# An unrolled attention and feed-forward program, with q and k as two float32r parts

### Which function is being tuned?

```python
def reference(...):
    x = x + layernorm(attention(layernorm(x)))
    x = x + layernorm(ffn(layernorm(x)))
    return x

def attention(x):                          # 16 heads of 8 elements
    q, k, v = split(x @ W_qkv + b_qkv)
    energy = einsum('bqhe,bkhe->bqhk', q, k)
    attn = softmax(energy) / sqrt(128)
    return einsum('bihv,bvhd->bihd', attn, v).reshape(B, N, E) @ W_out + b_out

def ffn(x):                                # W_exp 128 x 512, W_con 512 x 128
    h = butterfly(x @ W_exp + b_exp, up_weights, 512)      # nine stages of 2 x 2 mixes
    h = butterfly(gelu(h + up_bias), down_weights, 512)
    return h @ W_con + b_con + down_bias
```

### What does the change do?

The loops are unrolled. Only batch 0 is prepared ahead of the attention; the layer norms, q, k, v of batches 1 to 3 and the feed-forward of each finished block of 512 tokens are put into single steps of the attention, between the matmuls, and take turns in the same three PSUM banks. q and k are two float32r parts: a product is a matmul over 32 rows (4 pairs of parts x 8), and the two heads of a pair lie in rows 0 to 31 and 64 to 95. LEAD is 13 instead of 12. The attention sums go to the block's input within SBUF. The normalizing passes are on GpSimd; GELU is one 128 x 2048 instruction for each block, between exponentials.

```diff
-PARTS = 3
+PARTS = 2
-LEAD = 12
+LEAD = 13
+FRONT = {3: ("un", 0), 5: ("un", 1), 7: ("at", 0), 8: ("y", 0), 21: ("x1", 0), 22: ("h", 0), 23: ("h", 1),
+         24: ("h", 2), 25: ("h", 3), 29: ("z", 0), 30: ("z", 1), 31: ("z", 2)}
+PREP = {9: ("xt", 0), 10: ("xt", 1), 13: ("qk", 0), 14: ("qk", 1), 15: ("qk", 2), 16: ("qk", 3),
+        17: ("v", 0), 18: ("v", 1)}
...
-        qx = sb("qx", [P, 2, 2, HG, QH], BF16)
-        kx = sb("kx", [P, 2, HG, N], BF16)
+        qx = sb("qx", [P, NG, 2, QH], FP32R)
+        kx = sb("kx", [P, NG, 2, N], FP32R)
...
+            def max_pair(c, k):
...
+                for side in range(2):
+                    bank_read(ring.before("max", c, k, side))
+                for side in range(2):
+                    nc.tensor.matmul(ps[:, ring.bank("max", c, k, side), :],
+                                     sides(qx, SROWS, side)[:, g, j, t * P:(t + 1) * P],
+                                     sides(kx, SROWS, side)[:, g, j, k * 512:(k + 1) * 512],
+                                     start=True, stop=True).then_inc(max_scores, 1)
...
+            for s in range(TOTAL):
+                score_pair(s, 0)
+                if s + LEAD < TOTAL:
+                    max_pair(s + LEAD, 0)
+                if s > 0:
+                    weigh_v(s - 1)
+                score_pair(s, 1)
+                if s + LEAD < TOTAL:
+                    max_pair(s + LEAD, 1)
+                what = beside(s)
+                if what is not None:
+                    fill_beside(*what)
+            weigh_v(TOTAL - 1)
+            for what in LAST:
+                fill_beside(*what)
...
+            def gelu(t):
+                act.wait_ge(beside_by_act, ring.done["h", t, HC - 1])
+                nc.scalar.activation(hb[:, :, :], hb[:, :, :], ACT.Gelu).then_inc(gelu_done, 1)
```

More of the change, by code:

```diff
@@ L9 @@
 FP32 = mybir.dt.float32
-BF16 = mybir.dt.bfloat16
+FP32R = mybir.dt.float32r
 ALU = mybir.AluOpType
@@ new lines, with __init__, add, bank @@
+LAST = [("z", BLOCKS - 2, 3), ("un", BLOCKS - 1, 0), ("un", BLOCKS - 1, 1), ("at", BLOCKS - 1, 0),
+        ("y", BLOCKS - 1, 0), ("x1", BLOCKS - 1, 0)] + [("h", BLOCKS - 1, c) for c in range(HC)] + [
+        ("z", BLOCKS - 1, tt) for tt in range(BT)]
+class Ring:
+    def __init__(self):
+        self.place, self.full, self.done, self.owner = {}, {}, {}, []
+        self.counts = {"max": 0, "dve": 0, "act": 0, "qk": 4, "v": 2, "beside": 0}
+    def add(self, kind, *key):
+        n = len(self.owner)
+        by = READER.get(kind, "act")
+        self.counts[by] += 1
+        self.place[(kind, *key)] = n
+        self.done[(kind, *key)] = self.counts[by]
+        if kind != "max":
+            self.counts["beside"] += 1
+            self.full[(kind, *key)] = self.counts["beside"]
+        self.owner.append((by, self.counts[by]))
+    def bank(self, *key):
+        return ROT[self.place[key] % len(ROT)]
+    def before(self, *key):
+        n = self.place[key] - len(ROT)
+        return self.owner[n] if n >= 0 else None
@@ new lines, in count_ring, with pair @@
+def count_ring():
+    ring = Ring()
+    def pair(c, k):
+        for side in range(2):
+            ring.add("max", c, k, side)
+    for c in range(LEAD):
+        pair(c, 0)
+        pair(c, 1)
+        if c == STEPS + 1:
+            ring.add("m", 0, 0)
+    for s in range(TOTAL):
+        if s + LEAD < TOTAL:
+            pair(s + LEAD, 0)
+            pair(s + LEAD, 1)
+        what = beside(s)
+        if what is not None:
+            ring.add(*what)
+    for what in LAST:
+        ring.add(*what)
+    return ring
@@ L372, in _, with store_k @@
-            with sp.Fori(1, B) as bt:
-                for half in range(2):
-                    store_res(bt, half)
-            for half in range(2):
-                sp.wait_ge(res_stored[half], 16 * B)
+            def store_k(b, g0, g1, done):
+                for i in range(PARTS):
+                    sp.wait_ge(part1_ready if i == 0 else part2_ready, PIECES * b + 2)
+                    sp.dma_start(k_dram[b, g0:g1, :, i].rearrange("g s e j t -> (g s) (e j) t"),
+                                 qkp[g0 * 32:g1 * 32, 1, i, :].bitcast(FP32)).then_inc(done, 16)
@@ new lines, in store_q @@
+            def store_q(b, half, g0, g1, done):
+                for i in range(PARTS):
+                    sp.wait_ge(part1_ready if i == 0 else part2_ready, PIECES * b + 3 + half)
+                    for r in range(PARTS):
+                        sp.dma_start(q_dram[b, half, g0:g1, :, i, r].rearrange("g s e j t -> (g s) (e j) t"),
+                                     qkp[g0 * 32:g1 * 32, 0, i, half * QH:(half + 1) * QH].bitcast(FP32)
+                                     ).then_inc(done, 16)
@@ new lines, in _ @@
+            store_k(0, 0, 1, first_k)
+            sp.wait_ge(first_k, KST)
+            load_k(0, 0)
+            store_k(0, 1, NG, k_stored)
+            store_q(0, 0, 1, NG, q_stored[0])
+            load_unit(1)
+            load_unit(2)
+            load_unit(3)
+            load_m_rows(0)
+            store_q(0, 1, 0, NG, q_stored[1])
+            for u in range(UNITS):
+                if u >= 1:
+                    if u + 3 < UNITS:
+                        sp.wait_ge(exp_scores, 2 * STEPS * u)
+                        load_unit(u + 3)
+                    move_o(u - 1)
+                if u + 1 < UNITS:
+                    load_m_rows(u + 1)
+                b = u // (2 * NG) + 1
+                if u % (2 * NG) == 2 and b < B:
+                    store_k(b, 0, NG, k_stored)
+                    store_q(b, 0, 0, NG, q_stored[0])
+                    store_q(b, 1, 0, NG, q_stored[1])
+                if u % NG == 1 and u // NG >= 2:
+                    store_res(u // NG - 2)
@@ new lines, in batch_xn @@
+            def batch_xn(b):
+                pool.wait_ge(rstd_ready, b + 1)
+                if b == 1:
+                    pool.wait_ge(xt_mm0, 2)
+                else:
+                    pool.wait_ge(beside_mm, ring.full["xt", b - 1, 1])
+                for t in range(KT):
+                    last = nc.gpsimd.tensor_scalar(xn[:, t, :], x_all[:, b * KT + t, :], mv[:, b, t, 0:1],
+                                                   rstd[:, b, t:t + 1], ALU.subtract, ALU.mult)
+                last.then_inc(xn_ready, 1)
@@ new lines, in _ @@
+            pool.wait_ge(consts_ready, 5)
+            for side in range(2):
+                r = side * HALF + PROD
+                nc.gpsimd.memset(qx[r:r + 1, :, :, :].rearrange("p g j t -> p (g j t)").bitcast(FP32),
+                                 0.0).then_inc(zeros_ready, 1)
+                pool.wait_ge(zeros_ready, side + 1)
+                if side == 0:
+                    batch_rstd(0)
+                    pool.wait_ge(rstd_ready, 1)
+            nc.gpsimd.memset(vst[:, :, :, :, :, :].rearrange("p s t g h c -> p (s t g h c)"),
+                             math.sqrt(E)).then_inc(vones_ready, 1)
@@ L428, in _ @@
+            for b in range(1, B):
+                batch_rstd(b)
+            batch_xn(1)
             steps = [0]
@@ new lines, in add_y @@
+            def add_y(t):
+                pool.wait_ge(mv_y, t + 1)
+                scale(0)
+                for tt in range(BT):
+                    last = nc.gpsimd.tensor_scalar(yb[:, tt, :], yb[:, tt, :], mv3[:, 0, tt, 0:1],
+                                                   rs3[:, 0, tt:tt + 1], ALU.subtract, ALU.mult)
+                last.then_inc(y_normed, 1)
+                pool.wait_ge(y_normed, t + 1)
+                nc.gpsimd.tensor_tensor(x_all[:, t * BT:(t + 1) * BT, :], x_all[:, t * BT:(t + 1) * BT, :],
+                                        yb[:, :, :], ALU.add).then_inc(x1_ready, 1)
@@ new lines, in norm_x1, with add_z @@
+            def norm_x1(t):
+                pool.wait_ge(mv_x1, t + 1)
+                scale(1)
+                if t > 0:
+                    pool.wait_ge(beside_mm, ring.full["x1", t - 1, 0])
+                for tt in range(BT):
+                    last = nc.gpsimd.tensor_scalar(x1n[:, tt, :], x_all[:, t * BT + tt, :], mv3[:, 1, tt, 0:1],
+                                                   rs3[:, 1, tt:tt + 1], ALU.subtract, ALU.mult)
+                last.then_inc(x1n_ready, 1)
+            def add_z(t):
+                pool.wait_ge(mv_z, t + 1)
+                scale(2)
+                for tt in range(BT):
+                    last = nc.gpsimd.tensor_scalar(y2[:, tt, :], y2[:, tt, :], mv3[:, 2, tt, 0:1],
+                                                   rs3[:, 2, tt:tt + 1], ALU.subtract, ALU.mult)
+                last.then_inc(z_normed, 1)
+                pool.wait_ge(z_normed, t + 1)
+                nc.gpsimd.tensor_tensor(x_all[:, t * BT:(t + 1) * BT, :], x_all[:, t * BT:(t + 1) * BT, :],
+                                        y2[:, :, :], ALU.add).then_inc(res_ready, 1)
@@ L526, in _ @@
+            batch_xn(2)
+            for t in range(BLOCKS):
+                if t > 0:
```

(233 more changed lines are left out.)

997 lines of the change are left out of this document (334 added, 663 removed).

### What did one profiled run look like?

The page is one execution under the profiler, slowest core; times in us unless marked ns, Lnnn a source line. Parts: engine busy times, 40 slices in busy tenths (PEclk is TensorE's granted clock), DMA queues, the critical chain, the costliest instruction groups (busy, mean ns, idle before and its releaser), DMA issues.

```text
span 1038.5 us, 16682 instructions
## 1 busy us (share of the span) xinstructions
PE 909.4 (88%) x4804; PEld 301.8 (29%) x4804; DVE 773.2 (74%) x1646; ACT 595.8 (57%) x689; POOL 211.9 (20%) x217
## 2 busy tenths in 40 slices
PE   4628279879999999999899989898989999999996
PEld 2411022212222222222222222222222222234874
DVE  6629357858788888787878878787878787866673
ACT  2530045537566666566656666666656565677674
POOL 3637999930000000000000000000000000002564
PEclk9865578879999999998989998989999999999998
DMA  4334421410101101010101010101010102000111
GB/s 123 117 126 158 150 69 65 132 46 22 37 26 35 38 19 52 6 54 3 54 3 54 3 54 3 54 3 54 3 54 3 54 3 66 16 5 30 53 34 42
DMA packets 36913, 50.02 MB, mean 48 GB/s; under 512 B 5139, under 2 KB 27924, under 8 KB 35734
## 3 DMA queue, kind: packets, MB, share of 16 engines
q1 hardware_dynamic: 33330, 39.60, 12.6%
q0 software_dynamic: 2592, 9.44, 2.7%
q10 hardware_dynamic: 964, 0.66, 0.3%
HBM read 36.18 MB, written 13.11 MB: 47 GB/s over the span
## 4 chain that ended last, share of the span: by engine, by line
PE 58%; DMA 17%; SPq 12%; DVE 5%; issue 3%; POOL 2%; ACT 2%; POOLq 0%; DVEq 0%; ACTq 0%
PE ps L997 18%; PE ps L969 18%; PE ps L983 16%; DMA kx<-k_parts 12%; SPq L264 7%; DMA k_parts<-qkp 4%; SPq L335 2%; SPq L267 2%; DVE mx L761 2%; PE ps L1118 2%; PE ps L1112 2%; DMA qx<-mrow 1%; PE ps L1072 1%; POOL qkp L424 1%; POOL rstd L401 0%
## 5 line engine op out<-in xcount | busy, mean ns | idle before, releaser
L761 DVE TENSOR_REDUCE mx<-ps 128x1 f32<-128x512 f32 x1024 | 650.1, 684 | 182.1 <-PE ps L969 180.6
L596 ACT ACTIVATE pr<-ps 128x1024 f32<-128x1024 f32 x512 | 498.4, 1022 | 356.2 <-PE ps L983 356.2
L969 PE MATMUL ps<-kx,qx 72*128 72x512 bf16 x1024 | 375.2, 409 | 66.2 <-DMA kx<-k_parts 58.2
L983 PE MATMUL ps<-qx,kx 75*128 75x512 bf16 x1024 | 316.9, 393 | 24.9 <-DMA qx<-mrow 24.2
L997 PE MATMUL ps<-pr,vg 128*9 128x512 f32 x2048 | 284.8, 630 | 0.0
L969 PEld LDWEIGHTS ps<-kx,qx 72*128 72x128 bf16 x1024 | 82.0, 99 | 397.2 <-DVE mx L761 249.7
L483 POOL TENSOR_TENSOR ve<-mv,eps_c 128x8 f32<-128x8 f32 (+1 forms) x17 | 3.5, 206 | 735.2 <-DVE mv L833 728.9
L983 PEld LDWEIGHTS ps<-qx,kx 75*128 75x128 bf16 x1024 | 99.9, 101 | 145.9 <-DMA qx<-mrow 25.0
L997 PEld LDWEIGHTS ps<-pr,vg 128*9 128x9 f32 x2048 | 30.5, 88 | 110.2 <-issue 98.6
L1118 PE MATMUL ps<-wdn,qkf 128*128 128x128 f32 x256 | 32.6, 278 | 0.8 <-ACT qkf L618 0.8
L1118 PEld LDWEIGHTS ps<-wdn,qkf 128*128 128x128 f32 x256 | 30.1, 192 | 2.5 <-ACT qkf L618 2.0
(11 more groups left out here) (100 smaller groups left out, 410.2 us busy)
## 6 DMA issues: line engine op xcount, KB each, us to landing
qx<-q_parts SPq DMA_DIRECT2D x96, 96.0 KB
kx<-k_parts SPq DMA_DIRECT2D x48, 192.0 KB
wst<-L_ffn_up_weights POOLq DMA_DIRECT2D x9, 512.0 KB, 7.1
wst<-L_ffn_down_weights POOLq DMA_DIRECT2D x9, 512.0 KB, 4.1
q_parts<-qkp SPq DMA_DIRECT2D x12, 256.0 KB
k_parts<-qkp SPq DMA_DIRECT2D x12, 256.0 KB
v_ones<-vst SPq DMA_DIRECT2D x4, 576.0 KB
vg<-v_ones SPq DMA_DIRECT2D x16, 144.0 KB, 6.4
```

The source lines that it names most:

```text
L596: nc.scalar.activation(pr[:, n % 4, :, :], ps[:, 2 + 2 * j:4 + 2 * j, :], ACT.Exp).then_inc(exp_done, 1)
L761: nc.vector.tensor_reduce(mx[:, u % 2, col, k % 2:k % 2 + 1], ps[:, ROT[n % 3], :], AX.X, ALU.max).then_inc(max_read, 1)
L969: nc.tensor.matmul(ps[:, ROT[n % 3], :], qx[0:PROD, slot, qhalf, h, qt * P:(qt + 1) * P], kx[0:PROD, slot, h, half * 512:(half + 1) * 512] ...
L983: last = nc.tensor.matmul(ps[:, 2 + 2 * j + h, :], kx[0:ROWS, slot, 2 * j + h, kt * P:(kt + 1) * P], qx[0:ROWS, slot, half, 2 * j + h, :], ...
```

### How long did it take before?

| quantity | value |
|---|---|
| median of three runs | 1036.47 us (1032.97 to 1037.69) |
| profiled execution: its span | 1038.5 us |
| TensorE matmul busy | 909.4 us, 88% of the span |
| VectorE busy | 773.2 us, 74% |
| ScalarE busy | 595.8 us, 57% |
| GpSimd busy | 211.9 us, 20% |
| chain that ended last, largest shares | TensorE 58%, DMA 17%, SyncE's queue 12% |

### Did it help?

The kernel now needs 29.1% more time.

| | before | changed kernel |
|---|---|---|
| median | 1034.9 us (1032.97 to 1037.69, 4 runs) | 1344.78 us (1328.22 to 1372.12, 4 runs) |
| ratio | | 1.291, 95% interval 1.280 to 1.302 |
| span of the profiled execution | 1038.5 us | 1326.4 us |
| mean granted TensorE clock in it | 0.908 | 0.692 |
| ahead of the first exponential's scores | 135.4 us | 120.0 us |

The granted clock is the share of the full 2.4 GHz that TensorE was granted; 0.50 is its lower level, 1.2 GHz. One of the four runs of the changed kernel, 1372.12 us, counts as slow (mean clock 0.653), and the ratio and its interval leave it out.

The account below looks back on a forecast made before the run. TensorE and VectorE were taken to bound the attention steps together, TensorE a little ahead. 85 us to the first score, 794 us of steps and 45 us behind the last product summed to 924 us, range 865 to 1000 us.

Parts of the forecast that it names:

- The step that failed: In the 256 attention steps: cheaper score tiles let VectorE bound the step, about 3.0 us, or 3.35 us without overlap; 3.1 taken.
- The bare step at the full clock: Attention step without added work: VectorE's four reductions at 2.54 us plus 0.1 us of handing over.
- The work beside the steps: Work added within attention steps: VectorE about 12 us per block of 32 steps, 0.37 us a step; TensorE roughly 0.3 us.
- The first score: Ahead of the attention: three batches' projections, stores and load waits go, so it starts near 85 us, 50 us less.
- The tail: Behind the last product with v: one block's feed-forward remains as a serial chain, 45 us, 35 us less.
- The way to a slower kernel: In the score matmuls: float32r costs several passes without overlap, steps 3.65 us, 1064 us; slower by over 0.5%: chance 0.13.

### Why was the prediction wrong?

924 us was forecast, in 865 to 1000 us, with 0.84 on faster. The kernel took 1344.78 us after 1034.9 us. The main cause is TensorE's granted clock. The change cuts the rows of each score matmul from 72 and 75 to 33 and 35, and over so few rows the clock doesn't stay at its full level: the mean fell from 0.908 to 0.692. Two runs show it, one in each direction. With zero rows added to the changed kernel, up to 62 and 64 in each half, and nothing else touched (the padded kernel), it took 1127.31 us at a clock of 0.919. With the kernel before cut to 33 rows, and nothing else touched, it took 1572.51 us at a clock of 0.546. So more rows alone give back 217 of the 310 us. That isn't a share of the rows that adds up with others: with the few rows kept and bf16 operands in place of float32r, one run took 1166.37 us, 178 us less than the changed kernel.

Against the forecast the profiled execution's 1326.4 us are 402 us too long: 203 us in the steps that go with the clock, 157 us in the steps that remain without that, 35 us ahead of the first score and 7 us in the tail.

Point by point:

- **The step that failed: the score tiles get cheaper on TensorE, so VectorE bounds the step, at 3.0 us to 3.35 us.** It took for granted that TensorE would keep its clock, and put a loss of clock at nothing, neither in the sum nor among the ways to a slower kernel, though it quoted the granted clock of 0.95. The steps took 4.51 us. The pairs (the matmuls of two heads, one in each half of the rows) did overlap, so cheaper tiles came as forecast; but at the lower level TensorE bounds the step again: a bare step is 4.65 us against 3.00 us at the full one, and its matmuls fill all of it but 0.45 us of waiting. The padded kernel's steps take 3.72 us, so 0.79 us a step, 203 us in the profiled executions, is the clock.
- **The bare step at the full clock was put at 2.64 us and is 3.00 us** (with the first seven blocks' feed-forward left out, which shows steps with nothing beside them). I took VectorE's reads at 2.54 us and 0.1 us for handing over. Four reads take 2.63 us and VectorE then waits 0.39 us for the next pair. The handing over was mis-sized: waits of 0.33 to 0.52 us stood in the timeline of the kernel before already (0.52 us at 500.89 us, 0.33 us at 333.36 us). That a pair needs two of the three banks at once keeps this wait up is read from the timeline and was not tried alone.
- **The work beside the steps was put at 0.37 us a step.** The padded kernel's 3.72 us less the bare 3.00 us leave 0.72 us, twice that; this is an upper bound, since it includes the first steps at the lower level and the loads of the activation tables. That a transpose or projection, which takes one of the three banks between two pairs, delays TensorE and VectorE one after the other would explain it; no run shows it alone. Together the two terms make the padded kernel's step 3.72 us where 3.1 us was forecast: 0.62 us x 256 = 159 us of the miss (157 us without rounding). They are also where the padded kernel, with its clock back, loses its 9% on the kernel before: its steps are 129 us longer, its ends 44 us shorter.
- **The first score was put at 85 us and came at 120 us.** The rows of maxima, issued at about 99.6 us, landed 20.3 us later, behind the loads of the next groups on the same queue. Against the kernel before it is 15 us earlier, not 50.
- **The tail was put at 45 us and took 52.4 us.** This term was close: 28.7 us shorter than before, where 35 us was forecast.
- **The way to a slower kernel, float32r in several passes without overlap, at 1064 us,** isn't what happened. Pairs started 0.42 us apart at the lower clock, as single bf16 matmuls of 512 columns did in the kernel before cut to 33 rows. With both matmuls of a pair in the same half, so that they couldn't overlap, the kernel took 1817.22 us, but there too successive float32r matmuls started 0.43 us apart: one pass each. The 516 ns that stood for fp32 was a mean with shorter matmuls in it; those of 512 columns alone took 607 ns.
- **Two other stories fall.** TensorE's idle time is not the cause: in the variant without overlap it is busy 95.5 to 99.6% at a clock of 0.50, and the padded kernel is busy 82% at 0.98. Nor is it the work beside the steps: without the first seven blocks' feed-forward the clock was 0.623 and the time 1277.15 us, in one run.

What stays open: the changed kernel with bf16 operands over the same 33 and 35 rows took 1166.37 us at a clock of 0.789 in one run, so float32r operands make few rows worse, in a way that wasn't separated from their slower weight loads and the longer step. Nor do the runs tell whether the rows of one matmul count, or how much of such work a step holds: adding and cutting rows changed both. Computing the first pair of each step three times changed the second alone; the clock was higher for 200 us (0.85 against 0.57 to 0.58) and lower later, and the fastest run took 1360.94 us.

### What carries over to other kernels?

A rewrite that contracts over fewer rows, by fewer parts or by a cheaper type, can save nothing in time and lose the clock. Look at the granted clock in stretches of the steps first; if it fell, try the rows filled with zeros, which here cost no TensorE time, before anything else is judged. Durations from a kernel at the full clock may be summed for the new one only if its matmuls keep the clock, so forecast a second case at the lower level and see which engine bounds it there. Work put "beside" a loop whose engines hand over through three banks isn't free even where each engine shows idle time: here it cost up to 0.72 us a step, where VectorE's busy time for it had been estimated at 0.37 us.

### What did the runs show of the hardware?

A high busy share of TensorE doesn't give a high clock. In 100 us stretches it was 100% busy at 0.50 (bf16 over 33 rows), 99.55% at 0.50 (float32r over 33 and 35 rows without overlap), 94% at 0.95 (bf16 over 72 and 75 rows), and 83% at 0.98 (float32r pairs over 62 and 64 rows). A pair at the full level took 0.49 to 0.50 us over 33 and 35 rows as over 62 and 64, so the rows show only in the clock. The Trainium skill says in "TensorE: Matmul & The Clock Gate", Part 3, that with fewer than 128 rows most of the array sits idle. No run here shows the array itself. What they show is that the clock goes with the rows, and that rows of zeros count as well: 0.919 with them, 0.692 without.

At the lower level float32r pairs in separate halves of the rows started 0.42 us apart, as single bf16 matmuls of 512 columns did in the kernel before over 33 rows (two from 500.28 to 501.11 us in its timeline). In the same half successive float32r matmuls started 0.43 us apart (two in 1.05 us from 606.24 us, each 0.625 us long). So float32r took no second pass, and two halves side by side got through twice as much. The first two behind a pause took 1.22 us (from 605.22 us). The weight load of float32r is longer: 0.33 us at the lower level and 0.19 us at the full one over 33 rows (126.40 us in the changed kernel; 821.25 us in the one without feed-forward beside), where bf16 took 0.15 us over 33 rows at the lower level and 0.10 us over 72 rows at the full one (500.68 us in the kernel before cut to 33 rows; 501.13 us in the kernel before).
